# A block-wise triangular inverse in a decoder layer: ScalarE gathers and lays out the blocks, VectorE turns each set of blocks in one step, and the steps of all engines are put in a new order

**Profile.** How to read it: one execution, slowest core, us unless ns; L and a number is a source line. 1 busy time by engine, 2 the same in 40 slices (tenths; PEclk the granted TensorE clock), 3 DMA queues, 4 the chain that set the end, 5 groups by cost and what they waited for, 6 DMA issues and landing times.

```text
span 400.4 us, 7208 instructions; the slowest of 8 cores (395.1 to 400.4 us)
## 1 busy us (share of the span) xinstructions
PE 319.9 (80%) x2829; PEld 240.6 (60%) x2829; DVE 295.7 (74%) x693; ACT 191.5 (48%) x391; POOL 102.5 (26%) x100
## 2 busy tenths in 40 slices
PE   2989669988999998952030599999979998899994
PEld 1347447877886743420010259997547985688994
DVE  4799984786568558599999879657994369976653
ACT  1698424659834256821012256113326534669461
POOL 2000456873202007870001050024300264001000
PEclk9999986999999999986556599556999999999998
DMA  6939960000000000000100000000000000000000
GB/s 155 235 83 231 171 216 3 2 3 0 2 0 2 0 2 0 0 0 13 27 0 0 1 2 5 0 2 1 0 2 3 2 2 0 2 2 2 2 7 21
DMA packets 11117, 12.00 MB, mean 30 GB/s; under 512 B 3350, under 2 KB 8774, under 8 KB 11084
## 3 DMA queue, kind: packets, MB, share of 16 engines
q1 hardware_dynamic: 10364, 11.22, 11.4%
q10 hardware_dynamic: 720, 0.33, 0.3%
HBM read 11.27 MB, written 0.27 MB: 29 GB/s over the span
## 4 chain that ended last, share of the span: by engine, by line
PE 51%; DVE 26%; SPq 10%; ACT 5%; DMA 4%; issue 3%; POOL 1%; DVEq 0%; ACTq 0%
SPq L152 10%; PE ps L594 6%; PE ps L952 5%; PE ps L858 4%; DVE delta_x L1302 4%; DVE delta_prod L1292 4%; DMA delta_wout<-in_L_attn_WoutT 4%; PE ps L1532 4%; PE ps L1523 3%; DVE delta_qk L1257 3%; PE ps L878 3%; DVE all_lanes L1098 3%; PE ps L944 2%; PE ps L935 2%; DVE delta_x L1277 2%
## 5 line engine op out<-in xcount | busy, mean ns | idle before, releaser
L196 POOL TENSOR_TENSOR rstd<-spread,minus_half 128x1 f32<-128x1 f32 x24 | 13.4, 560 | 105.2 <-DVE spread L189 105.2
L877 PE MATMUL ps<-delta_causal,identb 128*128 128x512 bf16 x16 | 7.3, 454 | 34.3 <-DVE delta_qk L1257 34.2
L1073 POOL TENSOR_TENSOR delta_norm<-delta_norm,minus_half 128x8 f32<-128x8 f32 x8 | 13.4, 1682 | 70.2 <-DVE delta_norm L1125 70.1
L1066 POOL TENSOR_TENSOR all_lanes<-all_lanes,delta_beta 128x1024 f32<-128x1024 f32 x8 | 15.1, 1896 | 56.4 <-ACT all_lanes L1008 56.4
L858 PE MATMUL ps<-delta_wv,delta_xT 128*128 128x512 f32 x64 | 29.4, 605 | 0.0
L877 PEld LDWEIGHTS ps<-delta_causal,identb 128*128 128x128 bf16 x16 | 1.8, 111 | 42.6 <-issue 42.6
L1098 DVE TENSOR_TENSOR all_lanes<-ps,all_lanes 128x512 f32<-128x512 f32 x32 | 20.1, 684 | 9.5 <-PE ps L889 9.3
L1292 DVE TENSOR_TENSOR delta_prod<-delta_x 128x30 f32<-128x30 f32 (+14 forms) x60 | 21.4, 357 | 2.0
L952 PE MATMUL ps<-all_lanes 128*128 128x64 f32 x128 | 22.1, 350 | 0.1
L1302 DVE TENSOR_TENSOR delta_x<-delta_x,delta_prod 128x30 f32<-128x30 f32 (+14 forms) x60 | 20.6, 343 | 1.8
L952 PEld LDWEIGHTS ps<-all_lanes 128*128 128x128 f32 x128 | 21.2, 262 | 0.5 <-ACT all_lanes L1032 0.2
(11 more groups left out here) (289 smaller groups left out, 903.9 us busy)
## 6 DMA issues: line engine op xcount, KB each, us to landing
delta_wv<-in_L_attn_conv SPq DMA_DIRECT2D x4, 512.0 KB, 16.4
quant_n<-in_L_ffn_expert_w SPq DMA_DIRECT2D x1, 1024.0 KB, 8.2
early_context_wkv<-in_L_xattn_Wkv SPq DMA_DIRECT2D x1, 512.0 KB, 6.0
routed_w<-in_L_ffn_w1T SPq DMA_DIRECT2D x1, 512.0 KB, 5.4
routed_w<-in_L_ffn_w2T SPq DMA_DIRECT2D x1, 512.0 KB, 7.4
routed_w<-in_L_ffn_w3T SPq DMA_DIRECT2D x1, 512.0 KB, 7.5
early_delta_raw<-in_L_attn_WqkvT SPq DMA_DIRECT2D x2, 256.0 KB, 10.5
delta_wqk<-in_L_attn_WqkvT SPq DMA_DIRECT2D x1, 512.0 KB, 16.3
```

**Timings so far.**

| | before |
|---|---|
| median of 3 runs | 404.67 us (401.59 to 428.4) |
| profiled execution, slowest core's time | 402.33 us |
| its span (core 5) | 400.4 us |
| TensorE matmul busy | 319.9 us (80%) |
| VectorE busy | 295.7 us (74%) |
| ScalarE busy | 191.5 us (48%) |
| GpSimd busy | 102.5 us (26%) |
| mean granted TensorE clock, core 5 | 0.890 |

**Computes.**

```python
b_part, a_part = hidden @ W_b.T, hidden @ W_a.T
q, k, v = split(silu(causal_conv(hidden @ W_qkv.T, conv_w)))     # 8 key heads, 16 value heads, 64 wide
beta = sigmoid(b_part);  g = -exp(A_log) * softplus(a_part + dt_bias)
q = q * 64 ** -0.5
def step(S, inp):
    S = S * exp(g_t)
    delta = (v_t - einsum('bhkv,bhk->bhv', S, k_t)) * b_t
    S = S + k_t[..., None] * delta[..., None, :]
    return S, einsum('bhkv,bhk->bhv', S, q_t)
o = scan(step, 0, tokens)
h = rms_norm(o * silu(z)) * norm_weight
x = x + h @ W_out.T
```

**Change tried.**

`gather` (ScalarE, 4 copies of 32 partitions for each lane and half) puts the diagonal blocks of `n` side by side in a new tile `blocks`, and `spread` is then one transpose of 128 partitions where it was four of 32. `placed` is one transpose from `x` back into `blocks`, and `lay` (ScalarE, 4 copies of 32 partitions for a half) puts the inverses into `nb`. `second` reads the inverses from `blocks`; `solve0` waits for `lay`. The tile of half 0 takes free space in the lanes, that of half 1 takes the place of the queries in `qk`, so `gather.1` waits for `keys.0` of all lanes. The wait for `solve1.0` moves from `placed.1` to `lay.1`. The order strings of all engines are new; that of VectorE is shown. In it all 24 steps of the convolution (`c`) stand ahead of the first step of the inverse, where 12 stood behind it, and `n.1` and `p.1` of lanes 0 and 3 and `n.1` of lane 1 stand inside the inverse of half 0.

```diff
--- before.py
+++ after.py
@@ -45,7 +45,7 @@
         "tensor": "xT_ps ba_ps v_ps.0 z_ps.0 gram.0 keys.0 gram.1 keys.1 "
                   "first.0 second.0 solve0.0 carry.0 solve1.0 output.0 turn_h.0 out.0 v_ps.1 z_ps.1 "
                   "first.1 second.1 solve0.1 carry.1 solve1.1 output.1 turn_h.1 out.1",
-        "scalar": "xT ba silu_v.0 silu_z.0 decay.0 decay.1 keep_q.0 join.0 keep_u0.0 keep_u1.0 square.0 keep_hT.0 "
+        "scalar": "xT ba silu_v.0 silu_z.0 decay.0 gather.0 decay.1 gather.1 keep_q.0 join.0 keep_u0.0 keep_u1.0 square.0 keep_hT.0 "
                   "silu_v.1 silu_z.1 keep_q.1 join.1 keep_u0.1 keep_u1.1 square.1 keep_hT.1",
         "vector": "xn n.0 p.0 n.1 p.1 sub.0 gate.0 squares.0 mean.0 add_x.0 sub.1 gate.1 squares.1 mean.1 add_x.1 stats.0 stats.1 stats.2",
         "gpsimd": "rows.0 beta.0 rows.1 beta.1 root.0 scale_h.0 root.1 scale_h.1 rstd"},
@@ -69,7 +69,8 @@
              "scalar": "taps " + " ".join(" ".join(f"tap3.{c}" for c in half) + " " + " ".join(f"silu.{c}" for c in half) for half in (range(4), range(4, 8))),
              "vector": " ".join(f"tap{k}.{c}" for c in range(8) for k in (2, 1, 0))},
     "inverse": {"vector": " ".join(f"spread.{h} diagonal.{h} " + " ".join(f"product.{h}.{k} update.{h}.{k}" for k in COLUMNS)
-                                   + f" turned.{h}" + ("" if h else " zeros") + f" placed.{h}" for h in HALVES)},
+                                   + f" turned.{h}" + ("" if h else " zeros") + f" placed.{h}" for h in HALVES),
+                "scalar": "lay.0 lay.1"},
     "sizes": {"scalar": " ".join(f"size.{k}" for k in range(9))},
     "quant": {"vector": "borders decay.0 decay.1 decay.2 mask_keys scale.0 half.0 cut.0 split.0 split.1 split.2 split.3 decay.3 scale.1 half.1 cut.1",
               "scalar": "sign.0 decay_exp sign.1 scale_out",
@@ -82,22 +83,22 @@
 
 MERGE = {
...
     "vector": (
-        "w01113322213002301211321133012330123201132ww00233ww0ww1111w2211333322220ww33w1122w33122wwww3211001133221330000"
-        "22111130012033110331031111112200223302031333332232022222213000003233333333233000320000002221111122222220011111"
-        "010000000000ggggggggggggggggggggggggcccccccccccc0022113ii3iiiiiiiiiiiiiiiiiiiiiiiiiiiiiiiiiiiiiiiiiiiiiiicccci"
-        "iiiiiiiiiiiiiiicccccccc00112233ii1ii302iiiiiii1iiiiii11iiiiii2ii220i301330iiiiiiiiiiiiiii2iiiiiiiiiiiiiiiiiiii"
-        "0iii3213221211303322222202003333311111221133000002002113200210012230133022132223002112233000002223033322003111"
-        "100003103333323322222200000001113111113333331111111"),
+        "w0002230111233132012113221313122133201130211113101011wwww012233ww0w11333312100w222www3032ww20300322002300ww023"
+        "32130320211110012301111111133300322223020101333333333002022122222231000000323233233222222202233323303110110011"
+        "000000011101gggcccgggggggggggggggggggggccccccccc220011cccccc33cccccciiiiiii100iii33iiiiiiiiiiiiiiiiiiiiiiiiiii"
+        "iiiiiiiiiiiiiiiiiiiiiiiiiiii221iiiiiiii3iiiiiiiiiiiiiii0ii3ii33iiiiii2iiiiii0ii00iiiii3iiiiiiiiiiii2iiiii0i221"
+        "21011300013330000200021203023333001331102222203322111100133112320003220113302101200133333220003001332332223332"
+        "112211121112222231111111333322222221331111110000000"),
...
 CHAINS = {"g": ("gates",), "c": ("conv",), "i": ("inverse",), "s": ("sizes",), "w": ("quant",)}
 
@@ -802,6 +803,10 @@
     D_.n = [T.all_lanes(1024 * h, [8, 128]) for h in HALVES]
     D_.gd = [T.all_lanes(2048 + 1024 * h, [8, 128]) for h in HALVES]
     D_.v, D_.y, D_.z = (T.all_lanes(4096 + 512 * k, [8, 64]) for k in range(3))
+
+
+    queries = D_.qk[:, 0:2, :, :].rearrange("p c b n -> p (c b n)").rearrange("p (l i n) -> p l i n", l=B, i=8)
+    D_.blocks = [T.all_lanes(4608, [8, 32]), queries]
     D_.norm = [keep(f"delta_norm{h}", [128, B, 8]) for h in HALVES]
     conv = A["L1_attn_conv"]
     D_.small_in = T.mem.load("delta_small_in", [
@@ -914,7 +919,7 @@
                 for i in range(8):
                     for g in range(2):
                         rows, down = slice(64 * g, 64 * g + 32), slice(64 * g + 32, 64 * g + 64)
-                        mm = nc.tensor.matmul(T.ps[b][rows, 512 + 32 * i:544 + 32 * i], D_.qh[down, 8 * b + i, :], D_.nb[down, 8 * b + i, 32:64],
+                        mm = nc.tensor.matmul(T.ps[b][rows, 512 + 32 * i:544 + 32 * i], D_.qh[down, 8 * b + i, :], D_.blocks[h][down, b, i, :],
                                               start=True, stop=True)
                 mm.then_inc(st.tensor[b], 1)
             return step
@@ -922,6 +927,7 @@
         def solve0(h):
             def step(b):
                 pe.wait_ge(*st.done("scalar", f"silu_v.{h}", b))
+                pe.wait_ge(*inverse.done("scalar", f"lay.{h}"))
                 pe.wait_ge(*st.done("scalar", f"join.{h}", b))
                 for i in range(8):
                     mm = nc.tensor.matmul(T.ps[b][0:64, 64 * i:64 * i + 64], D_.nb[0:64, 8 * b + i, :], D_.v[0:64, b, i, :], start=True, stop=True)
@@ -1008,6 +1014,18 @@
                 nc.scalar.activation(D_.gd[h][:, b, :, :], T.ps[b][:, :], ACT.Exp).then_inc(st.scalar[b], 1)
             return step
 
+        def gather(h):
+            def step(b):
+                if h:
+                    for other in range(B):
+                        act.wait_ge(*st.done("tensor", "keys.0", other))
+                act.wait_ge(*st.done("vector", f"n.{h}", b))
+                for q in range(4):
+                    rows = slice(32 * q, 32 * q + 32)
+                    mm = nc.scalar.activation(D_.blocks[h][rows, b, :, :], D_.n[h][rows, b, :, rows], ACT.Copy)
+                mm.then_inc(st.scalar[b], 1)
+            return step
+
         def keep_q(h):
             def step(b):
                 act.wait_ge(*st.done("tensor", f"first.{h}", b))
@@ -1046,7 +1064,7 @@
 
         steps = {"xT": make_xT, "ba": make_ba}
         for h in HALVES:
-            steps |= {f"silu_v.{h}": silu_v(h), f"silu_z.{h}": silu_z(h), f"decay.{h}": decay(h), f"keep_q.{h}": keep_q(h), f"join.{h}": join(h),
+            steps |= {f"silu_v.{h}": silu_v(h), f"silu_z.{h}": silu_z(h), f"decay.{h}": decay(h), f"gather.{h}": gather(h), f"keep_q.{h}": keep_q(h), f"join.{h}": join(h),
                       f"keep_u0.{h}": keep_u(0, h), f"keep_u1.{h}": keep_u(1, h), f"square.{h}": square(h), f"keep_hT.{h}": keep_hT(h)}
         return steps
 
@@ -1268,14 +1286,28 @@
     x = D_.x
     band = lambda q: slice(32 * q, 32 * q + 32)
 
+    def scalar(act):
+        def lay(h):
+            def step():
+                act.wait_ge(*st.done("vector", f"placed.{h}"))
+                if h:
+                    for b in range(B):
+                        act.wait_ge(*delta.done("tensor", "solve1.0", b))
+                for q in range(4):
+                    mm = nc.scalar.activation(D_.nb[band(q), :, 32 * (q % 2):32 * (q % 2) + 32].rearrange("p (l i) t -> p l i t", l=B),
+                                              D_.blocks[h][band(q), :, :, :], ACT.Copy)
+                mm.then_inc(st.scalar[0], 1)
+            return step
+        return {f"lay.{h}": lay(h) for h in HALVES}
+
     def vector(dve):
         def spread(h):
             def step():
+                if h:
+                    dve.wait_ge(*st.done("vector", "placed.0"))
                 for b in range(B):
-                    dve.wait_ge(*delta.done("vector", f"n.{h}", b))
-                for q in range(4):
-                    mm = nc.vector.transpose(x[band(q), :, :], D_.n[h][band(q), :, :, band(q)].rearrange("p l i t -> p t l i"))
-                mm.then_inc(st.vector[0], 1)
+                    dve.wait_ge(*delta.done("scalar", f"gather.{h}", b))
+                nc.vector.transpose(x[:, :, :], D_.blocks[h].rearrange("p l i t -> p t l i")).then_inc(st.vector[0], 1)
             return step
 
         def diagonal(h):
@@ -1319,12 +1351,8 @@
 
         def placed(h):
             def step():
-                if h:
-                    for b in range(B):
-                        dve.wait_ge(*delta.done("tensor", "solve1.0", b))
-                for q in range(4):
-                    mm = nc.vector.transpose(D_.nb[band(q), :, 32 * (q % 2):32 * (q % 2) + 32].rearrange("p i t -> p t i"), x[band(q), :, :])
-                mm.then_inc(st.vector[0], 1)
+                dve.wait_ge(*st.done("vector", f"update.{h}.30"))
+                nc.vector.transpose(D_.blocks[h].rearrange("p l i t -> p t l i"), x[:, :, :]).then_inc(st.vector[0], 1)
             return step
 
         steps = {"zeros": zeros}
@@ -1333,7 +1361,7 @@
             steps |= {f"product.{h}.{k}": product(h, k) for k in COLUMNS} | {f"update.{h}.{k}": update(h, k) for k in COLUMNS}
         return steps
 
-    return {"vector": vector}
+    return {"scalar": scalar, "vector": vector}
 
 
 def biased_stage(nc, A, T):
```

(21 more changed lines are left out.)

**Effect.** The kernel now needs 5.6% less time.

The changed kernel took 381.0 us (380.0 to 381.7 in the comparable executions) against 405.7 us for the kernel before: ratio 0.944, 95% interval 0.934 to 0.954. The forecast was 387 us. The profiled executions can be compared stretch by stretch: 402.33 us and a span of 400.4 us before, 380.22 us and 378.4 us after, 22.0 us less span. The median span of the eight cores fell by as much, from 397.9 to 376.0 us.

What follows compares the result with a forecast made beforehand. The prediction took VectorE to set the pace from the first spread to the first placement's end and at the second inverse's end: 16.8 + 4 - 5 = 16 us off 402 us, 386, then 387 us for TensorE's limit; range 377 to 398.

Steps and rivals of the forecast that it cites:

- Three of four transposes lie on the path: 16.8 us: On VectorE, spread 0, placed 0 and spread 1 each give back 5.6 us as one wide transpose, 16.8 us together.
- the window it read over 240 to 280 us: TensorE busy 38.5 of the 40 us from 240 us on, so starting it earlier was to move its whole tail.
- The last transpose counts nothing, because TensorE has other work: Placed 1, behind the second inverse: nothing counted, as half 1's value projections fill most of that time on TensorE.
- The order gives back the 4.2 us idle time and otherwise only moves work: Convolution ahead of the inverse lets gram 1 and keys 1 run under it; VectorE's idle wait goes, 4 us gained.
- Gathers and layout cost 5 us: Copies added on ScalarE: 2 us for each of two gathers and 1 us for the layout before solve 0.
- TensorE may become the limit, which takes back a little: On TensorE's tail from 240 us on: it may become the limit there, moving the forecast from 386 to 387 us.

**Why the prediction was right, and where its steps were not.**

The forecast of 387 us, 377 to 398, held; measured were 381.0 us, ratio 0.944 (0.934 to 0.954). The direction and the engine were right: VectorE held everything up through the first inverse, while TensorE stood idle. But of the terms of the sum only one stands, and that one in the new order alone. That the total came out within 6 us is in part luck.

**The main cause.** TensorE's joining stage, the run of small matmuls behind the first inverse on VectorE, begins at 211.9 us in place of 236.9 us. The transpose that ends this inverse comes only 1.0 us earlier; the other 24.0 us are the distance between it and the stage. The stage's first matmuls of a lane also wait for VectorE's products of that lane for the second half of the heads. Before, these stood behind the inverse, its placement, eight convolution steps and 4.2 us of idle time; in the new order those of two lanes are done inside the inverse. The narrower work keeps the start and what follows it early. Neither does it alone: with the new transposes, gathers and layouts in the old order the kernel took 1.005 (1.002 to 1.009) of the time before; with the new order, gathers and layouts and the transposes cut in four again, 1.012 (1.006 to 1.017); with both, 0.944. In the second of these the stage began 19.4 us earlier than before, but TensorE then waited 8.0 us for the placement and 5.3 us for a subtraction behind the next transpose, and lost 9.7 us more where the last transpose stands.

When filler matmuls on TensorE held the changed kernel's stage back by 16.0 us, the span grew by 14.2 us with VectorE's work unchanged, so the end follows the start of the stage and not the sum of VectorE's work. In that run the second inverse on VectorE began 14.1 us later too, since its gather is queued on ScalarE behind evictions of the stage. That TensorE and not this inverse sets the pace there is read from the trace of the changed kernel: from 249 us on it is busy 69.5 of 70 us.

**"Three of four transposes lie on the path: 16.8 us."** True in the new order only: with all four cut into bands there, the first output projection comes 17.0 us later. In the old order the same saving moved the start of the stage by 11.7 us and the end by nothing, since the stage took 48.9 us in place of 38.1 us. It ran 44.1 us at half clock where it had run 25.0 us. The forecast took a saving on VectorE as a saving of the whole, and did not ask what speed TensorE would have when it started earlier, though the window it read over 240 to 280 us shows a mean clock of 0.66.

**"The last transpose counts nothing, because TensorE has other work."** This step failed. With that transpose alone cut into bands of 32 partitions the kernel took 390.3 and 390.5 us, 9.4 us more than the changed one. In the kernel before, a value projection and two `z` projections covered it. With everything earlier the work at hand no longer did: TensorE waited 2.4 us for it and 1.6 us for a GpSimd step right after, and then ran almost 14 us at half clock, which did not happen in the changed kernel.

**"The order gives back the 4.2 us idle time and otherwise only moves work."** This step was far too small. The idle time for the keys did go. But what the new order does is to let the joining stage start 2.1 us behind the start of the transpose of the first inverse; in the old order with the same transposes it starts 20.3 us behind it (204.9 and 225.2 us). With the short transposes in both, the step from the old order to the new is worth about 6% of the time (1.005 to 0.944). The forecast read the new order string for what VectorE would no longer wait for, and not for which TensorE stage it releases first. With the convolution alone moved ahead in the kernel before, which is the part of the order that the forecast had in mind, it became slower: 1.024 (1.017 to 1.031). The forecast also counted nothing for the stages behind the layer, where the new order's kernels take 59.9 us in place of 64.1 us; which of the new strings does that was not tested.

**"Gathers and layout cost 5 us."** Wrong in place: the first inverse waits for no gather, the second waits 4.2 us for the last one, queued behind the 4.2 us layout on ScalarE. What gathers and layout cost in time was not measured by itself, so the size stays open. That second inverse ends at 258 us, and TensorE, busy without a gap from 249 us on, never waits for it.

**"TensorE may become the limit, which takes back a little."** It is the limit from 221 to 319 us, waiting 0.6 us at most at a time. Between the start of the stage and the layer's last addition 7.2 us were given back: the stretch at half clock is 37 us long in place of 27 us, which is 5 us of them; the rest is not accounted for.

**The sum.** Told in one order of steps, the new order with gathers and layouts but banded transposes lost 4.7 us of span where the forecast's terms lose 1 us, and the transposes then won 26.7 us where it counted 16.8 us. Told in the other, the transposes with gathers and layouts lost 4.5 us where it counted a gain of 12 us, and the order then won 26.5 us where it counted 4 us. The forecast added terms that work only together, and its errors partly cancelled.

**What stays open.** What makes the clock fall inside the joining stage. It fell after waits of 2 to 3 us in several kernels, but in the kernel before it also fell at 250 us with TensorE busy 4.94 of the 5 us ahead. Of two placements of the gathers in the old order, both left such a wait, so an old order without one was not tried. Nor was one of the moves of the new order tried by itself, such as the products of the second half inside the first inverse: that they release the stage is read from the traces and the waits in the code. Dense filler in the idle time ahead of the stage raised the clock and did not keep it.

**What to carry to other kernels.**

When an engine is relieved, look for the stage of another engine that waits for it, and read which step releases that stage: the gain begins with the shift of its start, and the order decides whether a shorter step becomes one. Then ask whether what the stage waits for inside comes in time too; with slow transposes a start 19.4 us earlier gained nothing. Read TensorE's granted clock over the shifted stage before adding up, since work that is moved earlier can land in a half-speed stretch and give all of it back (11.7 us earlier, 0 us gained). And a step that was covered before is not covered after: charge it again at the new times.

**What the runs showed of the hardware.**

A VectorE transpose of 1024 fp32 elements in each partition took 1.9 to 2.1 us whether it covered 32 or 128 partitions, so cutting it by partitions cost almost four times the time (7.7 us in place of 1.9 us). On ScalarE a copy of 32 partitions took 0.41 us for 256 elements in each and 1.05 us for 1024, and an evaluation over 128 partitions with 1024 elements in each 1.02 us.

TensorE ran at half clock for 37 us through the joining stage of the changed kernel, 33 of them busy, and for 50 us in the kernel with the convolution first, 47 of them busy. Most matmuls there work on 32 or 64 rows. In both the clock rose a few us after the output and value projections on 128 rows began; in the changed kernel they began at 246.4 us and the clock was full at 250 us. In the kernel before the same small matmuls had 13 us at full clock. The waits were short against the price: in the kernel with the last transpose in bands, 4.0 us of waits went with almost 14 us at half clock, about 6.7 us of lost time.
